# Graph layers on one core: gathers by one-hot matmul over edges sorted by tile of dst and src

### What is the reference?

```python
# 1: twice: h @ W_self + (segment_sum(h[src], dst) / deg) @ W_neigh + b;   x += result
# 2: relation layer, a table of 8 rows per node
h2 = einsum(relu(einsum(h, weight1) + bias1), weight2)          # node, relation, feature
x += relu(segment_sum(h2[src, rel_type] * edge_weight1, dst) + bias2)
# 3: gated layer, sums by src
gate = silu(edge_attr @ W1.T + b1) @ W2.T + b2
gate += sum(emb[z[src]] * (emb[z[dst]] @ adaptW.T))             # one number per edge
mj = node_mult[dst]
agg = segment_sum(gate * h[dst] * (cutoff(dist) * mj), src) / segment_sum(mj, src)
x += layernorm(h + agg) * gamma + beta
# 4: softmax over the edges of each dst
ex = exp(w - segment_max(w, dst)[dst])
x += elu(segment_sum(h[src] * ex / segment_sum(ex, dst)[dst], dst))
```

### Which lines change?

The edges are sorted by (tile of `dst`, tile of `src`): 625 buckets, each filled up to blocks of 64 edges, two blocks per chunk. The number of chunks becomes 1134, in 63 turns of 18. The counts and places come from bf16 one-hot matmuls (`count_phase`, and a new part of `sort_phase`), in place of the loops over buckets on VectorE. `keys_phase` reads the edge fields back and writes rows of lane numbers. In three of the four sums there is no indirect DMA: TensorE picks the node rows by a transposed one-hot (written by VectorE from broadcast lane rows) times a table in SBUF that holds each float32 value as three bf16 parts (hi, mi, lo: 147 columns with the degree column), and adds them with a second one-hot. In the first two sums ScalarE copies the 147 columns back to bf16. In the gated and softmax sums VectorE adds the three parts up, multiplies, and, with ScalarE, splits the product into three parts again. `send_pass` and `source_pass` are gone: the gated pass adds by `src` from the same order. `relation_sums` still gathers with GpSimd, now 1134 times, and also computes the adapt number, each edge's candidate for the maximum and the finished gates, which it stores.

```diff
-BUCKETS = TILES + 1                 # 52 turns of 16 chunks: 832
+BUCKETS = TILES * TILES
+BLK = 64
+UN = 3
+HALF = 3 * UN
+TURN = 2 * HALF                     # 63 turns of 18 chunks: 1134
+WIDE = 3 * F1                       # 147
+PITCH = 2 * F1
...
+def neighbour_sums(nc, s, d, name):
...
+                def gather(i, ahead, u):
+                    b, h = u % 3, u // 3
+                    tiles = block_regs(s, pe, s.tabs[0], i * 6 + (ahead * 6 + u), u % 2, TILES - 1)
...
+                    for c in range(UN):
+                        for q in range(Q):
+                            last = pe.matmul(rows[b][:, c * WIDE:(c + 1) * WIDE], hot_t[h][q][:, b * UN + c, :],
+                                             s.xp[:, bass.ds(tiles[c * Q + q], 1), :], start=q == 0, stop=q == Q - 1)
...
+                def add(i, u):
...
+                    for c in range(UN):
+                        pe.matmul(acc[:, bass.ds(places[c], PITCH)], hot_d[h][:, b * UN + c, :], msg[b][:, c, 0:PITCH],
+                                  start=False, stop=False, skip_group_check=True)
+                        last = pe.matmul(acc[:, bass.ds(places[c] + F1, F1)], hot_d[h][:, b * UN + c, :], msg[b][:, c, PITCH:WIDE],
+                                         start=False, stop=False, skip_group_check=True)
...
+                        act.copy(msg[b][:, :, :], rows[b][:, 0:UN * WIDE].rearrange("p (c w) -> p c w", w=WIDE)).then_inc(s_msg, 1)
...
+                        for q in range(Q):
+                            last = dve.tensor_scalar(block_of(hot_t[h][q][:, :, :], q), block_of(chunked(keys[h]), q), s.lane[:, 0:1], None, ALU.is_equal)
...
+                        for c in range(HALF):
+                            last = dve.tensor_scalar(hot_d[h][:, c, :], s.iota_b[:, :], s.edge[:, bass.ds(i * TURN + (h * HALF + c), 1), LANE_D],
+                                                     None, ALU.is_equal)
...
+def weighted_sums(nc, s, d, name, gated):
...
+                    if gated:
+                        for q in range(Q):
+                            w = slice(q * BLK, (q + 1) * BLK)
+                            last = dve.tensor_tensor(hot_e[h][q][w, :, :], mid(s.iota[w, :], HALF),
+                                                     bc(s.edge[w, bass.ds(i * TURN + h * HALF, HALF), LANE_S], P), ALU.is_equal)
...
+                def recombine(i, u):
...
+                    dve.tensor_tensor(low[u][:, :, :], low[u][:, :, :], part(b, 1), ALU.add).then_inc(s_half, 1)
+                    dve.wait_ge(s_half, i * 6 + (u + 1))
+                    if gated:
+                        dve.tensor_tensor(s.top_e[:, bass.ds(k, UN)], low[u][:, :, F], part(b, 0)[:, :, F], ALU.add)
+                        dve.tensor_tensor(near[u][:, :, 0:F], low[u][:, :, 0:F], part(b, 0)[:, :, 0:F], ALU.add).then_inc(s_near, 1)
+                    else:
+                        dve.tensor_tensor(full[u][:, :, :], low[u][:, :, :], part(b, 0), ALU.add).then_inc(s_near, 1)
...
+                        dve.tensor_tensor(full[u][:, :, 0:F], full[u][:, :, 0:F], near[u][:, :, 0:F], ALU.mult).then_inc(s_full, 1)
+                    else:
+                        dve.tensor_tensor(full[u][:, :, :], full[u][:, :, :], bc(s.ex[:, bass.ds(k, UN)], F1), ALU.mult).then_inc(s_full, 1)
...
+                    dve.tensor_tensor(low[u][:, :, :], full[u][:, :, :], msg[u][:, :, 0:F1], ALU.subtract).then_inc(s_rest, 1)
...
+                    dve.tensor_tensor(msg[u][:, :, PITCH:WIDE], low[u][:, :, :], msg[u][:, :, F1:PITCH], ALU.subtract).then_inc(s_msg, 1)
...
+def relation_sums(nc, s, d):
+    G, H = 6, 3
...
+                with pool.Fori(0, TURNS) as i:
+                    for h in range(H):
+                        pool.wait_ge(s_staged, i * 3 + (h + 1))
+                        pool.sem_inc(s_go, 1)
+                        for u in range(G):
+                            pool.indirect_dma_start(rows[h][:, u, :], None, d.table_r,
+                                                    bass.IndirectOffsetOnAxis(ap=stage[h][:, u:u + 1], axis=0)).then_inc(s_rows[h], 16)
...
-        edge_pass(nc, s, d, "sum1", d.table, W0, F + 1, source, ranks=ranks, find_max=True)
+        keys_phase(nc, s, d)
+        neighbour_sums(nc, s, d, "sum1")
...
-        edge_pass(nc, s, d, "sum2", d.table, W0, F + 1, source, ranks=ranks, join_max=True, adapt=True)
+        neighbour_sums(nc, s, d, "sum2")
...
-        edge_pass(nc, s, d, "sum3", d.table_r, F, F, related, weight=s.edge[:, :, WEIGHT], ranks=ranks, edge_max=True)
+        relation_sums(nc, s, d)
+        max_phase(nc, s, d)
         join_phase(nc, s, d, "join1", "relation")
-        send_pass(nc, s, d, ranks.rows)
-        source_pass(nc, s, d)
+        weighted_sums(nc, s, d, "sum3", True)
         join_phase(nc, s, d, "join2", "gated")
-        edge_pass(nc, s, d, "sum4", d.table, W0, F + 1, source, weight=s.ex)
+        weighted_sums(nc, s, d, "sum4", False)
```

More of the change, by code:

```diff
@@ L44 @@
 TAIL_P, TAIL_U = divmod(TAIL, U)
-BUCKETS = TILES + 1
[L46 to L55, removed]
+PADS = GROUPS * GROUP - E
+BLK = 64
+Q = P // BLK
+BLK_BITS = 6
+Q_BITS = 1
+UN = 3
+HALF = 3 * UN
+TURN = 2 * HALF
+CHUNK_BOUND = ((E + TILES * TILES * (BLK - 1)) // BLK + TILES * (Q - 1)) // Q
+TURNS = -(-CHUNK_BOUND // TURN)
+SLOTS = TURNS * TURN
+UNITS = SLOTS // UN
+ROWS = SLOTS * P
+REGS = UN * Q + UN
+UC = -(-UNITS // P)
+SEG = 126
+SEGS = SLOTS // SEG
+CENTER = 65536
+BUCKETS = TILES * TILES
+WIDE = 3 * F1
+PITCH = 2 * F1
+PER_BANK = 5
+BANKS = TILES // PER_BANK
+LANE_S, LANE_D, REL, WEIGHT, CUT = range(5)
 META = 8
 EDGE = F + META
-MSG = 52
-W0 = 96
-BUCKET_COLS = 64
 CUTOFF = 6.0
@@ L119, in node_rows, with split3 @@
     return dram[t0 * P:t1 * P, :].rearrange("(t p) f -> p t f", p=P)[p0:p1]
-def put_table(eng, table, tile, words, sem):
-    eng.dma_start(table.rearrange("(t p) w -> p t w", p=P)[:, :, 0:words], tile).then_inc(sem, 16)
+def split3(dve, steps, value, parts, width, rest):
+    hi, mi, lo = (parts[:, :, n * width:n * width + value.shape[2]] for n in range(3))
+    steps.done(dve.tensor_copy(hi, value))
+    steps.done(dve.tensor_tensor(rest, value, hi, ALU.subtract))
+    steps.done(dve.tensor_copy(mi, rest))
+    steps.done(dve.tensor_tensor(lo, rest, mi, ALU.subtract))
 def layernorm_relu(dve, act, s, x, h, tmp, stat, steps, ln_var, ln_std, turn, relu=True):
@@ L310, in _ @@
[L310 to L321, removed]
@@ L480, in put_tiles @@
-def put_tiles(sp, chunk_tile, ranks, done):
-    sp.dma_start(chunk_tile.rearrange("(j p u) -> p j u", p=P, u=G), ranks.tile_i[:, :, :]).then_inc(done, 16)
-def sort_phase(nc, s, d, rows):
+                dve.memset(blank[:, :], 0.0)
+                steps.done(dve.tensor_copy(iota_t[:, :], s.iota[:, 0:TILES]))
+                keys = s.tiles[:, :, :].rearrange("p k n -> p (k n)")
+                hots = s.hot[:, :, :].rearrange("p k (n t) -> p (k n) t", n=2)
+                for b in range(CHUNKS // BATCH):
+                    w = slice(b * 2 * BATCH, (b + 1) * 2 * BATCH)
+                    dve.tensor_tensor(hots[:, w, :], bc(keys[:, w], TILES), mid(iota_t[:, :], 2 * BATCH), ALU.is_equal).then_inc(s_hot, 1)
@@ new lines, in _ @@
+                dve.tensor_scalar(s.run[:, :], start[:, :], float(BLK), float(CENTER), ALU.mult, ALU.subtract)
+                dve.tensor_tensor(diag[:, :, :], bc(start[:, :], TILES), mid(s.ident[0:TILES, 0:TILES], TILES), ALU.mult).then_inc(s_diag, 1)
+                dve.wait_ge(s_row, 1)
+                steps.done(dve.tensor_copy(row[:, :], row_ps[:, :, :].rearrange("p a b -> p (a b)")[:, 0:BUCKETS]))
+                for n in range(UC * UN * Q):
+                    last = dve.tensor_scalar(cmp[:, n, :], row[:, :], s.iota_block[:, n:n + 1], None, ALU.is_le)
@@ new lines, in sort_phase @@
+        act_t = sb("act_t", [2 * F + 1, V * P])
+        hot = [sb(f"hot{h}", [P, U, 2 * TILES], BF16) for h in range(2)]
+        hot_t = [sb(f"hot_t{h}", [2 * TILES, U * P], BF16) for h in range(2)]
+        seen = [sb(f"seen{h}", [TILES, 2, U, TILES], BF16) for h in range(2)]
+        every = sb("every", [TILES, U, TILES])
+        same = sb("same", [P, U, P], BF16)
+        rank = sb("rank", [P, U])
+        picked = sb("picked", [P, U, 2 * TILES])
+        base = sb("base", [P, U])
+        edge = [sb(f"edge{h}", [P, U, EDGE]) for h in range(2)]
@@ new lines, in sort_phase @@
+        at = [sb(f"at{h}", [P, U], I32) for h in range(2)]
+        tr_ps = ps("attr_ps", [P, V * P])
+        z_ps = ps("z_ps", [P, V * P])
+        g_ps = ps("gate_ps", [P, 512])
+        hot_ps = ps("hot_ps", [P, U, P], BF16)
+        seen_ps = ps("seen_ps", [P, 512])
+        dot_ps = ps("dot_ps", [P, U, P])
+        pick_ps = ps("pick_ps", [P, U, 64])
+        s_w, s_wt, s_wc, s_zero, s_tail = sem("w"), sem("wt"), sem("wc"), sem("zero"), sem("tail")
+        s_attr = [sem(f"attr{h}") for h in range(2)]
@@ L561, in pair, with gates @@
+                def gates(g):
+                    pe.wait_ge(s_act, g + 2)
```

(189 more changed lines are left out.)

1432 lines of the change are left out of this document (759 added, 673 removed).

### Where does the old version spend its time?

How to read it: one execution, slowest core, us unless ns; L and a number is a source line. 1 busy time by engine, 2 the same in 40 slices (tenths; PEclk the granted TensorE clock), 3 DMA queues, 4 the chain that set the end, 5 groups by cost and what they waited for, 6 DMA issues and landing times. The chain is left out here.

```text
span 7438.7 us, 88433 instructions
## 1 busy us (share of the span) xinstructions
PE 4601.8 (62%) x19203; PEld 3842.5 (52%) x19204; DVE 3163.0 (43%) x9715; ACT 881.8 (12%) x2244; POOL 4963.1 (67%) x5040
## 2 busy tenths in 40 slices
PE   0598888455555777777666666645445489333333
PEld 0355554344444677777466666644444389333333
DVE  7400000455554566666266666643333345322222
ACT  0233333000000111111100000011111100000000
POOL 1377777777776677777177777767777700577776
PEclk9999999999999999999955555555555555555555
DMA  3011111421112111112111111121111122121112
GB/s 41 24 39 38 39 38 36 52 40 39 39 39 33 39 37 38 38 38 37 44 19 18 18 18 18 18 34 40 40 40 40 38 61 60 36 39 39 39 39 37
DMA packets 495035, 271.55 MB, mean 37 GB/s; under 512 B 390664, under 2 KB 447651, under 8 KB 494756
## 3 DMA queue, kind: packets, MB, share of 16 engines
q0 software_dynamic: 161232, 191.56, 13.3%
q1 hardware_dynamic: 330320, 78.10, 5.5%
q10 hardware_dynamic: 3460, 1.63, 0.1%
HBM read 213.18 MB, written 57.75 MB: 36 GB/s over the span
## 5 line engine op out<-in xcount | busy, mean ns | idle before, releaser
L741 POOL DMA_INDIRECT sum_rows<-table,sum_stage x2496 | 2425.6, 972 | 1233.0 <-issue 681.4
L874 PE MATMUL sum_acc<-sum_scaled,sum_onehot 128*128 128x48 f32 (+1 forms) x3328 | 805.6, 417 | 1004.8 <-DVE sum_scaled L785 1004.8
L874 PEld LDWEIGHTS sum_acc<-sum_scaled,sum_onehot 128*128 128x128 f32 x3328 | 740.6, 327 | 1098.2 <-issue 1098.2
L874 PE MATMUL sum_acc<-sum_rows,sum_onehot 128*128 128x49 f32 x3328 | 804.2, 416 | 639.2 <-DMA sum_rows<-table,sum_stage 639.0
L874 PEld LDWEIGHTS sum_acc<-sum_rows,sum_onehot 128*128 128x128 f32 x3328 | 742.5, 328 | 763.1 <-issue 762.7
L741 POOL DMA_INDIRECT sum_rows<-table_r,sum_stage x832 | 881.8, 1060 | 350.9 <-issue 252.4
L955 POOL DMA_INDIRECT sorted<-send_msg,send_stage x832 | 808.9, 972 | 259.2 <-issue 258.6
L626 POOL DMA_INDIRECT sorted<-edge,at x816 | 783.5, 960 | 275.9 <-issue 256.3
L756 DVE TENSOR_SCALAR sum_onehot<-iota,edge 128x128 f32<-128x128 f32 x3328 | 757.3, 309 | 148.2 <-DVE rank_count L357 33.3
L709 ACT CAST sum_stage<-edge 128x4 int32 (+1 forms) x832 | 162.5, 197 | 3585.3 <-PE sum_acc L874 3477.6
L1002 PE MATMUL send_h<-h,send_turned 128*128 x1664 | 403.1, 417 | 162.2 <-ACT send_turned L928 162.2
(11 more groups left out here) (271 smaller groups left out, 5313.3 us busy)
## 6 DMA issues: line engine op xcount, KB each, us to landing
sum_rows<-table,sum_stage POOLq DMA_INDIRECT x2496
source_msg<-sorted SPq DMA_DIRECT2D x52, 416.0 KB, 3.4
send_gate<-sorted SPq DMA_DIRECT2D x208, 96.0 KB, 2.2
attr<-in_edge_attr_dram SPq DMA_DIRECT2D x100, 160.0 KB
sum_rows<-table_r,sum_stage POOLq DMA_INDIRECT x832
sorted<-send_msg,send_stage POOLq DMA_INDIRECT x832
sorted<-edge,at POOLq DMA_INDIRECT x816
table_r<-rel_out SPq DMA_DIRECT2D x25, 192.0 KB
```

Source lines behind the costliest of these rows:

```text
L741: pool.indirect_dma_start(rows[h][:, u, :], None, table, bass.IndirectOffsetOnAxis(ap=stage[h][:, u:u + 1], axis=0)).then_inc(s_rows[h], 16)
L874: last = pe.matmul(acc[:, bass.ds(tiles[u], 1), 0:used], onehot[h][:, u, :], scaled[h][:, u, 0:used], start=False, stop=False, skip_group_ ...
```

### How fast was the old version?

| what | value |
|---|---|
| median of the measured times | 7437.76 us (7436.32 to 7440.26) |
| span of the profiled execution | 7438.7 us |
| busy: POOL, PE, DVE, ACT | 4963.1, 4601.8, 3163.0, 881.8 us |
| indirect DMAs of GpSimd in sort, four sums, send | 816 + 3328 + 832 |
| stretches of 100 us, roughly: sort; sums 1, 2, 3; send; source; sum 4 | 270 to 1,335; 1,340 to 2,375, 2,420 to 3,510, 3,725 to 4,855; 4,880 to 5,940; 5,975 to 6,335; 6,345 to 7,410 |

### What did the forecast say?

GpSimd's indirect DMAs were taken to bound the kernel. Removing 4,610 us for four passes of 3,240 gains 1,370; relation sums cost 470 more, additions 80, 150, 30 and 30, leaving about 610: 6,820 us, range 6,350 to 7,400.

### Faster or slower?

The kernel now needs 39.8% more time.

The kernel after takes 10398.08 us (10389.41 to 10399.17) against 7438.22 us before: a ratio of 1.3976, with a 95% interval of 1.3956 to 1.3996. It is slower by 2,960 us.

A forecast was written before the change was run, and what follows sets the result against it.

The forecast's parts named there:

- The three plain sums, the send and the source pass that go: Old kernel's sums of about 1,035, 1,090 and 1,065 us, send and source 1,060 + 360 us: 4,610 us taken away.
- the additions: Outside the passes: sort chain 80 us, lane rows read back and written 150, counting and filling 32 MB 30, maximum 30.
- VectorE's work in the gated and softmax passes: Products 10 us a turn, one-hots 6.3 us gated and 4.6 softmax; with waits 18 and 15 us a turn.
- Its product of 147 columns: VectorE's 128x147 product in the gated and softmax passes: about 0.31 us, five and a half in each of six units.
- in the first two TensorE bounds: First two sums: 72 bf16 matmuls a turn at 0.1 to 0.15 us, register loads some 9 us, 580 us each.
- in the gated and softmax passes VectorE bounds: Gated and softmax sums: VectorE sets the time, 1,130 and 950 us.
- The rival that was named: TensorE's register loads and VectorE's waits make passes 900, 900, 1,400, 1,200 us; about 8,100 us whole; slower had chance 0.11.
- The relation sums: GpSimd stays the bound with 1,134 gathers at 1.35 us: 1,530 us, with stalls 1,600, 470 more than before.

### Why was the prediction wrong?

The main cause: in the four one-hot passes (the two neighbour sums that come first, the gated sum and the softmax sum) TensorE's sequencer loads nine registers for every three chunks (the tiles to read and the places to add to), and these loads, not the matmuls, set the pace. With the registers loaded once per pass, so that the choice of tile is left out and the same matmuls run, the kernel took 7,059 us in place of 10,398, below the 7,438 us of the kernel before. The loads turn a gain of about 5% into a loss of 40%. The trace records them: 3,024 loads in the four passes, of 3,151 us in all.

**What was right.** The three plain sums, the send and the source pass that go were read as 4,610 us of the old kernel. All outside the four one-hot passes and the relation sums was forecast at 1,980 us, with 290 us added for a longer sort, the lane rows, the counting and the maximum. It measured 10,387 - 6,869 - 1,825 = 1,693, about what the same rest of the kernel before took (7,438 - 4,610 - 1,130 = 1,698), so the additions were too high. VectorE's work in the gated and softmax passes was sized well: forecast 1,130 and 950 us, and 1,176 and 815 once the loads were out. Its product of 147 columns was put at 0.31 us "between" the times of 196 and 512 columns; 147 lies below both, but the line through them drawn on gives 0.31, and 0.31 was measured.

**The step that failed: "in the first two TensorE bounds ... with register loads some 9 us, so 580 us each".** A turn of 18 chunks took 1,678 / 63 = 26.6 us. Its 72 matmuls at 0.12 us are already 8.9 us, so the loads were put at next to nothing; they are more than half. A unit of three chunks takes 4.44 us, TensorE is busy for 1.77 of it, and it stands idle 1.7 us behind a load of six registers and 0.9 us behind a load of three, with no engine named as releaser. The loads themselves last 1.47 us (0.82 in every fourth unit) and 0.78 us, 788 us in each pass. Taking them out took 2.40 us off a unit, 907 us off each of the first two passes; that is more than the 788 us of the loads alone; the rest is put down to the register work and the gaps around each load. Without the loads these passes took 771 us, still 191 more than forecast.

**The second step that failed: "in the gated and softmax passes VectorE bounds".** With the loads in, the passes took 1,827 and 1,687 us while VectorE was busy 102 and 91 of every 200 us: TensorE's sequencer held it back there as well. With the loads out they took 1,176 and 815 us, VectorE was busy 154 and 183 of 200, and constant addresses in place of registers changed nothing more (1,177 and 813). The forecast for these two was right about VectorE's time and wrong about which engine ends last.

**The rival that was named.** The prediction did name register loads and waits as the strongest way to a slower kernel, with 900 us for each of the first two passes and about 8,100 us in all, and gave a slower kernel a chance of 0.11. The mechanism was right and the size was about half: each of these passes took 1,678 us.

**Why the kernel before did not show it.** It loads the same kind of registers, but its loads were short and few, and its TensorE had long float32 work to run meanwhile or waited for the gathered rows anyway. Its loads of four registers took 0.33 us and those of sixteen, in the pass that summed by source, 1.11 us; all start at a multiple of four entries:

```profile
L646 PEldq TENSOR_LOAD <-chunk_tile_i x1040: 330/334/525, 1330.6 to 7407.5; - x174
...
L646 PEldq TENSOR_LOAD <-source_tile x52: 1102/1106/1108, 5974.6 to 6323.4; - x52
```

Together they last 406 us, against 3,724 us for those of the kernel after, the relation sums' 573 us included. In the pass by source the windows show no gap at all (TensorE is busy 10.00 of 10 us, with 49 matmul records):

```profile
6100.00:6110.00 10.00, 10.00 (x49) 10.00 (x48) 5.24 (x24) 0.00 (x0) 0.00 (x0) 0.50 0.16 44
```

Sixteen chunks there are 32 such records of 10 / 49 = 0.20 us, 6.5 us of work, and a load of 1.11 us fits under it: while the one at 6104.9 us runs, TensorE goes on starting matmuls 0.21 us apart. The bf16 matmuls of three chunks, 1.77 us, do not cover loads that last 2.2 us in most units. The Trainium skill, in "Perfetto Trace Analysis", section "Sequencer Loop", says that a sequencer reads one instruction after the other, pushes those of its engine into a queue, and executes control instructions itself; the pauses around the loads, 1.72 and 0.91 us, and the matmuls that went on during the load of the kernel before agree with that.

**How the table lies.** A load of six or nine registers took 0.82 or 0.85 us when its first entry was a multiple of four, and 1.47 or 2.17 us otherwise. The kernel gives each unit nine entries, so only every fourth unit starts so. An estimate from these durations: had every load of six started at such an entry, each pass would hold about 378 * 0.75 * (1.47 - 0.82) = 184 us less of loads. No run tried it.

**Not the clock, not mainly the addresses.** TensorE's granted clock was 0.50 in these passes, with the loads and without them (40% and 88% busy in the first sum), and the time of the first two more than halved. The clock did differ from the kernel before, which had 1.00 until its first sum where the kernel after had 0.63 on average; yet the first sum began at 1,331 us in the one and 1,370 in the other. Taking each matmul's address from a register has a price, 0.12 us a matmul against 0.06 with a fixed address, both at 0.50. With constant tile numbers and places, so that no address came from a register, the kernel took 6,053 us, 1,006 less than with the registers loaded once, nearly all of it in the first two sums; the clock was granted in full there, and how much of the gain that made stays open. In the gated and softmax sums it changed nothing.

**The relation sums.** Forecast 1,600 us, measured 1,825. Loading their registers once brought them from 1,833 to 1,663 us; what holds them above 1,600 stays open.

### What carries over to other kernels?

A matmul whose tile is chosen by a register costs sequencer time that no busy column shows: count it per matmul and per load, and compare it with the matmul work that is there to hide it. When float32 work is cut into short bf16 matmuls, what used to lie hidden under it sets the pace; a load per three chunks is then too often. An idle engine whose releaser is "issue", in gaps that grow with the number of registers, is the sign; asking the trace for the line of the load then gives its duration. Look at the spread of that duration too: here it came in two lengths, by where in the table the load started.

### What did the runs show of the hardware?

- A load of registers on TensorE's sequencer took 0.78 us for three, 1.47 for six, 2.17 for nine and 4.52 for eighteen, about 0.25 us a register. Where it started at a multiple of four entries (16 bytes) it took 0.33 us for four, 0.82 for six, 0.85 for nine, 1.11 for sixteen and 1.60 for eighteen. That the start decides is read from the order of the long and short loads.
- Matmuls with an address from a register started 0.12 us apart, with 98 columns as with 49; with fixed addresses the pair of 98 and 49 took 0.12 to 0.13 us, both at a granted clock of 0.50, which is 1.2 GHz.
- The first sum had a granted clock of 1.00 (2.4 GHz) in a stretch where its matmuls had fixed addresses and TensorE was busy 95 of 100 us, and 0.50 in one where it was busy 176 of 200 us with addresses from registers.
